# Fewer small VectorE operations in the routing and the layer norms of a tower of scan and experts

**Profile.** One profiled execution on the slowest core, in us unless ns is written; L12 is line 12 of the kernel. 1 busy time (PEld: TensorE's weight loads), 2 busy tenths in 40 slices (PEclk: granted clock), 3 DMA queues, 4 the chain that ended last, 5 costly groups with the idle time before them and its releaser, 6 DMA issues.

```text
span 917.4 us, 17822 instructions
## 1 busy us (share of the span) xinstructions
PE 708.5 (77%) x5348; PEld 455.5 (50%) x5349; DVE 591.2 (64%) x1148; ACT 472.4 (51%) x791; POOL 499.8 (54%) x428
## 2 busy tenths in 40 slices
PE   3143688776868669587785778799999999999992
PEld 1011132232413324133241556688888888888882
DVE  5999979788696886968879263665543333333330
ACT  3243345655456464554643817367755555555550
POOL 3377788766968878787796306342222323222222
PEclk9995677787877777768797888989999999999997
DMA  6999501001121121211202113355532333232322
GB/s 209 298 297 297 143 24 57 26 12 58 48 64 42 36 76 41 64 43 35 64 24 62 47 58 86 91 144 146 152 61 48 48 49 52 47 52 47 47 23 23
DMA packets 63984, 74.30 MB, mean 81 GB/s; under 512 B 5895, under 2 KB 57646, under 8 KB 63664
## 3 DMA queue, kind: packets, MB, share of 16 engines
q1 hardware_dynamic: 51632, 57.90, 21.9%
q0 software_dynamic: 12288, 15.58, 10.1%
HBM read 31.44 MB, written 43.52 MB: 82 GB/s over the span
## 4 chain that ended last, share of the span: by engine, by line
PE 58%; DVE 14%; ACT 9%; issue 6%; POOL 0%; DMA 0%; POOLq 0%; ACTq 0%; DVEq 0%
PE bank L1800 6%; PE bank L1802 6%; PE bank L1801 6%; PE ybank L1719 6%; DVE weights L1232 4%; PE pre L1732 4%; PE pre L1824 3%; PE pre L1826 3%; PE pre L1825 3%; PE ybank L1824 3%; PE ybank L1825 3%; PE ybank L1826 3%; PE bank L1661 2%; ACT arena L874 2%; PE bank L1700 2%
## 5 line engine op out<-in xcount | busy, mean ns | idle before, releaser
L772 POOL DMA_INDIRECT out<-arena x64 | 102.8, 1607 | 226.8 <-DVE arena L1531 197.4
L750 POOL TENSOR_TENSOR weights<-weights,arena 128x512 f32<-128x512 f32 x128 | 184.8, 1445 | 45.5 <-DVE weights L1238 30.2
L1800 PE MATMUL bank<-arena,weights 128*128 128x256 f16 x512 | 141.9, 277 | 14.9 <-issue 7.3
L945 ACT ACTIVATE arena<-bank 128x512 f32<-128x512 f32 x128 | 76.4, 597 | 131.9 <-PE bank L1802 126.9
L1512 DVE SCALAR_TENSOR_TENSOR arena<-arena 128x512 f16<-128x512 f32 x128 | 87.4, 690 | 85.6 <-ACT arena L949 85.3
L1801 PE MATMUL bank<-arena,weights 128*128 128x256 f16 x512 | 141.3, 276 | 0.0
L1802 PE MATMUL bank<-arena,weights 128*128 128x256 f16 x512 | 140.9, 275 | 0.0
L874 ACT ACTIVATE arena<-bank 128x504 f32<-128x504 f32 x100 | 59.4, 594 | 128.4 <-PE bank L1661 125.4
L1661 PE MATMUL bank<-arena 64*128 64x256 f16 x256 | 61.1, 328 | 54.3 <-DVE arena L1155 15.2
L1719 PE MATMUL ybank<-weights,sel 128*32 128x512 f32 x512 | 98.7, 857 | 0.0
L726 POOL TENSOR_TENSOR weights<-weights,arena 128x504 f32<-128x504 f32 x55 | 70.7, 1285 | 49.1 <-DVE weights L1232 47.3
(11 more groups left out here) (285 smaller groups left out, 1602.3 us busy)
## 6 DMA issues: line engine op xcount, KB each, us to landing
dispatch_rows<-weights SPq DMA_DIRECT2D x18, 1192.5 KB, 16.3
arena<-in_w SPq DMA_DIRECT2D x64, 256.0 KB, 3.3
arena<-dispatch_rows SPq DMA_DIRECT2D x33, 265.0 KB, 2.9
out<-rows SPq DMA_DIRECT2D x8, 512.0 KB, 3.2
weights<-in_a_log SPq DMA_DIRECT2D x1, 2048.0 KB, 10.5
weights<-level_scratch SPq DMA_DIRECT2D x1, 1024.0 KB, 5.6
out<-arena POOLq DMA_INDIRECT x64, 3.8
weights<-in_w_inT SPq DMA_DIRECT2D x2, 256.0 KB, 2.9
```

What stands on the lines that cost most here:

```text
L750: g.tensor_tensor(pair, pair, c_sb[c % 2].unsqueeze(1).to_broadcast([P, 2, PAIRS]), ALU.mult).then_inc(odd_p, 1)
L772: g.indirect_dma_start(out=out, out_offset=bass.IndirectOffsetOnAxis(tok_i[s][:, k:k + 1], 0), in_=y_sb[s][:, k, :], in_offset=None, compu ...
L1800: mm(o, wh, x_T[s][:, 0, c, :], start=(c == 0), stop=False)
```

**Old kernel.**

| what | value |
|---|---|
| time, median of 3 runs | 914.47 us (914.23 to 916.13) |
| time of the profiled execution, its span | 919.17 us, 917.4 us |
| TensorE busy | 708.5 us (77%) |
| VectorE busy | 591.2 us (64%), 1148 instructions |
| GpSimd busy | 499.8 us (54%) |
| ScalarE busy | 472.4 us (51%), 791 instructions |
| mean granted TensorE clock | 0.862 |
| chain that ended last, by engine | PE 58%, DVE 14%, ACT 9%, issue 6% |

**Task.**

```python
h = level_emb[levels] * SCALE
h = h + attn(_layernorm(h), ...)      # selective scan over 128 steps, then a layer norm:
    # (pre - mu) * rsqrt(var + LN_EPS) * gamma + beta
h = h + ffn(_layernorm(h), router_w, w1, w2)

# in ffn, with N tokens, E = 8 experts, K = 2, C = int(1.25 * N / E * K)
logits = x_flat @ router_w.T
top_v, top_i = top_k(softmax(logits), K)
top_v = top_v / sum(top_v)
for k in range(K):
    onehot = one_hot(top_i[:, k], E)
    pos = take(cumsum(onehot, axis=0), top_i[:, k]) - 1    # place of the token in its expert
    keep = pos < C
    slot = where(keep, top_i[:, k] * C + pos, E * C)       # where its row is sent
    # y = gelu(expert_in @ w1) @ w2, gathered back and weighted by top_v * keep
```

**Patch.** The small constant under the root of both layer norms is no longer added by VectorE: ScalarE reads the variances in `mv` and takes the constant as the bias of its root. ScalarE also copies the logits out of PSUM. The token numbers in the payload are written by an iota of GpSimd ahead of a chunk's first `send`, in place of an addition and a conversion on VectorE. TensorE adds up the counts of earlier tiles and the totals in PSUM with 8 small matrix products in place of 2, so `place` has 9 operations in 7 steps where it had 17 in 12. VectorE now frees the count bank with its second reading of it, one routing step later. The lists of tiles read `seen` under its new shape.

```diff
-        def count_bank(cp):
-            return item_bank("N", cp, 0)[:, 0:2 * P].rearrange("p (k f) -> p k f", k=2)[:, :, 0:TILES * 2 * NE]
+        def places_bank(cp):
+            return item_bank("N", cp, 0)[:, 0:TILES * 2 * NE].rearrange("p (j f) -> p j f", j=TILES)
+
+        def totals_bank(cp):
+            return item_bank("N", cp, 0)[:, P:P + 2 * NE]
...
                 if j == 0 and k == 0:
                     pool.wait_ge(route_done, cp + 1)
                     pool.wait_ge(rows_init, 16 * (2 * INIT_PARTS + 1))
+                    wait(pool, scattered[cp % 2], 16 * 2 * TILES * (cp // 2))
+                    g.iota(payload[cp % 2][:, :, XW - 1:XW].bitcast(i32), pattern=[[P, TILES], [0, 1]], base=cp * CHUNK,
+                           channel_multiplier=1).then_inc(ids_ready, 1)
+                    pool.wait_ge(ids_ready, cp + 1)
...
                 if q == A_STD1:
                     act.wait_ge(var1, cp + 1)
-                    A(nrm[:, 1, :], nrm[:, 0, :], ACT.Sqrt).then_inc(std1, 1)
+                    A(nrm[:, 1, :], mv[:, :, 1], ACT.Sqrt, bias=eps_c[:, :]).then_inc(std1, 1)
                 if q == A_STD2:
                     act.wait_ge(var2, cp + 1)
-                    A(nrm[:, 1, :], nrm[:, 0, :], ACT.Sqrt).then_inc(std2, 1)
+                    A(nrm[:, 1, :], mv[:, :, 1], ACT.Sqrt, bias=eps_c[:, :]).then_inc(std2, 1)
...
+                if q == A_LOGITS:
+                    act.wait_ge(b_ready, b_at["L", cp, 0] + 1)
+                    wait(act, hot_ready, cp)
+                    A(lg[:, :, :], logit_bank(cp), ACT.Copy).then_inc(logit_taken, 1)
...
-            def aggregate():
+            def aggregate(ready):
                 after()
 
                 done(v.tensor_copy(carried[:, :], bn6[:, 0, 0:1]))
                 for j in range(TILES):
-                    done(v.bn_aggr(mv[:, j, :], bn6[:, j, :]))
-
-            def variance(ready):
-                after()
-                v.tensor_scalar(nrm[:, 0, :], mv[:, :, 1], EPS, None, ALU.add).then_inc(ready, 1)
...
-                    dve.wait_ge(b_ready, b_at["L", cp, 0] + 1)
-                    v.tensor_copy(lg[:, :, :], logit_bank(cp)).then_inc(logit_taken, 1)
-                    return
-                if i == 1:
                     dve.wait_ge(logit_taken, cp + 1)
-                after()
-                if i < 4:
-                    first_max(lg[:, :, :], 0, i - 1)
+                else:
+                    after()
+                if i < 3:
+                    first_max(lg[:, :, :], 0, i)
+                elif i == 3:
+                    done(first_max(lg[:, :, :], 0, 3))
                 elif i == 4:
-                    done(first_max(lg[:, :, :], 0, 3))
-                elif i == 5:
                     done(v.scalar_tensor_tensor(lg2[:, :, :], hot[:, :, 0, :], -1.0e30, lg[:, :, :], ALU.mult, ALU.add))
-                elif i < 9:
-                    first_max(lg2[:, :, :], 1, i - 6)
+                elif i < 8:
+                    first_max(lg2[:, :, :], 1, i - 5)
+                elif i == 8:
+                    first_max(lg2[:, :, :], 1, 3).then_inc(hot_ready, 1)
                 elif i == 9:
-                    first_max(lg2[:, :, :], 1, 3).then_inc(hot_ready, 1)
-                elif i == 10:
 
                     dve.wait_ge(hot_ready, cp + 1)
                     done(v.tensor_tensor(top[:, 2, :], top[:, 0, :], top[:, 1, :], ALU.subtract))
                     done(v.tensor_tensor(dif[:, :, :], hot[:, :, 0, :], hot[:, :, 1, :], ALU.subtract))
-                elif i == 11:
+                else:
                     done(v.tensor_tensor(payload[cp % 2][:, :, HID:HID + NE], dif[:, :, :],
                                          top[:, 2, :].unsqueeze(2).to_broadcast([P, TILES, NE]), ALU.mult))
-                    done(v.tensor_scalar(tok_f[:, :], tok_f[:, :], float(CHUNK), None, ALU.add))
-                else:
-                    done(v.tensor_copy(payload[cp % 2][:, :, XW - 1:XW].bitcast(i32), tok_f[:, :].unsqueeze(2)))
-
-            CHOOSE_STEPS, PLACE_STEPS = 13, 12
+
+            CHOOSE_STEPS, PLACE_STEPS = 11, 7
 
             def place(cp, i):
                 flat = "p j k e -> p j (k e)"
+                pairs = [P, TILES, 2, NE]
                 if i == 0:
                     dve.wait_ge(b_ready, b_at["N", cp, 0] + 1)
-                    v.tensor_copy(counts[:, :, :], count_bank(cp)).then_inc(cnt_taken, 1)
+                    wait(dve, cnt_taken, cp)
+                    done(v.tensor_tensor(pos[:, :, :, :].rearrange(flat), places_bank(cp),
+                                         seen[:, :].unsqueeze(1).to_broadcast([P, TILES, 2 * NE]), ALU.add))
                     return
+                after()
                 if i == 1:
-                    dve.wait_ge(cnt_taken, cp + 1)
-                after()
-                if i < 5:
-                    done(v.tensor_tensor(seen[:, i, :], counts[:, 1, (i - 1) * 2 * NE:i * 2 * NE], seen[:, i - 1, :],
+                    v.tensor_tensor(seen[:, :], totals_bank(cp), seen[:, :], ALU.add).then_inc(cnt_taken, 1)
+                    done(v.scalar_tensor_tensor(slot[:, :, :], pos[:, :, 1, :], float(CAP),
+                                                row_base[:, :].unsqueeze(1).to_broadcast([P, TILES, NE]), ALU.min, ALU.add))
+                    done(v.tensor_scalar(drop[:, :, :, :].rearrange(flat), pos[:, :, :, :].rearrange(flat), float(CAP), DROP,
+                                         ALU.is_gt, ALU.mult))
+                elif i == 2:
+                    done(v.scalar_tensor_tensor(slot[:, :, :], pos[:, :, 0, :], float(CAP), slot[:, :, :], ALU.min, ALU.add))
+                elif i == 3:
+                    done(v.tensor_tensor(drop[:, :, :, :], drop[:, :, :, :], slot[:, :, :].unsqueeze(2).to_broadcast(pairs),
                                          ALU.add))
+                elif i == 4:
+                    done(v.tensor_tensor(mul1[:, :, :, :].rearrange(flat), hot[:, :, :, :].rearrange(flat),
+                                         drop[:, :, :, :].rearrange(flat), ALU.mult))
                 elif i == 5:
-
-                    done(v.tensor_tensor(pos[:, :, :, :].rearrange(flat),
-                                         counts[:, 0, :].rearrange("p (j f) -> p j f", j=TILES), seen[:, 0:TILES, :], ALU.add))
-                elif i == 6:
-                    done(v.tensor_copy(seen[:, 0, :], seen[:, TILES, :]))
-                    done(v.tensor_scalar(kept[:, :, :, :].rearrange(flat), pos[:, :, :, :].rearrange(flat), float(CAP),
-                                         None, ALU.min))
-                    done(v.tensor_tensor(mul2[:, :, :, :].rearrange(flat), hot[:, :, :, :].rearrange(flat),
-                                         pos[:, :, :, :].rearrange(flat), ALU.mult))
-                elif i == 7:
-                    done(v.tensor_tensor(slot[:, :, :], kept[:, :, 0, :], kept[:, :, 1, :], ALU.add))
-                    done(v.tensor_reduce(red2[:, :, :], mul2[:, :, :, :], AX.X, ALU.add))
-                elif i == 8:
-                    done(v.tensor_tensor(slot[:, :, :], slot[:, :, :],
-                                         row_base[:, :].unsqueeze(1).to_broadcast([P, TILES, NE]), ALU.add))
-                    done(v.tensor_scalar(drop[:, :, :], red2[:, :, :], float(CAP), DROP, ALU.is_gt, ALU.mult))
-                elif i == 9:
-                    for k in range(2):
-                        done(v.tensor_tensor(mul1[:, :, k, :], hot[:, :, k, :], slot[:, :, :], ALU.mult))
-                elif i == 10:
                     done(v.tensor_reduce(red1[:, :, :], mul1[:, :, :, :], AX.X, ALU.add))
                 else:
 
-                    v.tensor_tensor(slot_i[cp % 2][:, :, :], red1[:, :, :], drop[:, :, :], ALU.add).then_inc(route_done, 1)
+                    v.tensor_copy(slot_i[cp % 2][:, :, :], red1[:, :, :]).then_inc(route_done, 1)
                     dve.wait_ge(route_done, cp + 1)
...
                 oh = hot[:, :, :, :].rearrange("p j k e -> p (j k e)")
-                mm(count_bank(cp)[:, 0, :], tri[:, :], oh, start=True, stop=True)
-                mm(count_bank(cp)[:, 1, :], ones[:, :], oh, start=True, stop=True).then_inc(b_ready, 1)
+                F = 2 * NE
+                places, totals = item_bank("N", cp, 0)[:, 0:TILES * F], totals_bank(cp)
+                mm(places, tri[:, :], oh, start=True, stop=False)
+                for j in range(1, TILES):
+                    mm(places[:, j * F:], ones[:, :], oh[:, 0:(TILES - j) * F], start=False, stop=(j == TILES - 1))
+                for j in range(TILES):
+                    last = mm(totals, ones[:, :], oh[:, j * F:(j + 1) * F], start=(j == 0), stop=(j == TILES - 1))
+                last.then_inc(b_ready, 1)
```

More of the change, by code:

```diff
@@ L224, in program @@
         nrm = sb("nrm", [P, 4, TILES])
-        carried = sb("carried", [P, 1])
+        carried, eps_c = sb("carried", [P, 1]), sb("eps_c", [P, 1])
         ident = sb("ident", [P, P])
@@ L237, in program @@
```

(41 more changed lines are left out.)

**Predicted.** In the scan phase no engine is full; a chain of waits alternating between VectorE and TensorE with ScalarE bounds it. 2.1 us per chunk, 15 us over seven, about 1 in the last, taken as 15.5 off: 899 us, between 889 and 911.

**After the run.** New time over old: 0.9897, so faster.

The kernel after takes 905.81 us, the median of 12 runs (898.68 to 912.04), against 914.57 us for the kernel before (12 runs, 913.12 to 919.51). The ratio is 0.9897, 95% interval 0.9875 to 0.9919, so the gain is 8.8 us by the medians. The profiled executions differ by more, 919.17 against 906.84 us, since that of before lies 4.6 us above its median: lengths out of these two traces say where the time went, and the medians how much it was.

A forecast was written before the change was run, and what follows sets the result against it.

The forecast's parts named there:

- about 30 us were counted: VectorE beside GpSimd: operations removed, 4.3 us per chunk, 30 us over seven chunks, not all of it on the path.
- The term for the conversion: End of the choice of experts: removing the token numbers' conversion saves VectorE 1.1 us per chunk, on the path.
- a quarter of its saving: `place`, where TensorE and ScalarE hold the chain: of its 2 us per chunk a quarter counts, 0.5 us.
- six more small matrix products: TensorE, counts for `place`: about 0.4 us per chunk, set against the gain with an iota, a copy and a later-freed bank.
- about 2 us per chunk: VectorE's stretch of the chain: conversion, first guard and logits copy together save this much on the path.
- the 20 to 25 that the prediction read: Scan phase: us of a chunk of about 56 us in which the chain of waits runs through VectorE.
- 2.1 were forecast: Scan phase, net gain in us per chunk: 2.0 + 0.5 - 0.4, 15 us over seven chunks.
- 1 us for the last: Last chunk: a gain of about 1 us, beside 15 us over the seven others.
- The strongest way to the other side: Stalls move to the next operation, VectorE and TensorE wait about 0.8 us per chunk: 921 us; slower had chance 0.06.

**Why the prediction was right in its direction and too large.**

Forecast were 899 us, between 889 and 911; measured were 905.8 us, inside the range, with 8.8 us gained where 15.5 were forecast. That VectorE would be relieved by far more than the kernel gains was right: about 30 us were counted, 28 measured.

**The main cause of the outcome is the conversion of the token numbers, which left the end of the choice of experts.** There VectorE alone holds the kernel: between 317 and 321 us of the trace before, TensorE works 0.11 us and VectorE 3.96 us. In six of the eight chunks the conversion took 1.27 to 1.28 us there; in the last two, without a product of GpSimd beside it, 0.17 us. With the token numbers alone written by GpSimd the kernel took 906.28 us against 915.24 us (ratio 0.9919, interval 0.9893 to 0.9945). With the conversion kept on VectorE but moved into the last steps of the computation of the places, it took 907.66 us against 914.92 us (ratio 0.9929). The whole change gave 0.9897. So 0.7 of the 1.0% was to be had without taking any operation off an engine. What the other parts add on top of the token numbers is 2 us by the ratios, and the intervals overlap.

**Why the conversion was dear.** Most of its 1.27 us is waiting: without GpSimd beside it the same operation takes 0.17 us. In the trace before, GpSimd's product of 512 columns starts at 373.84 us, the conversion at 373.86 us, and both last 1.27 us. Moved, the conversion starts at 323.72 us, GpSimd's next product at 323.77 us, and the conversion is done in 0.16 us. The Trainium skill says so in "SBUF — State Buffer", section "Who interferes with whom": a cast on VectorE can take the port pair that it shares with GpSimd, whoever issues first keeps it for a whole instruction, and the other blocks. The two starts and lengths above agree with it.

**The term for the conversion was right.** The prediction read about 1.1 us per chunk, in seven chunks, out of the rows (the mean of six of 1.27 and one of 0.17 us) and put it on the path, by a chain of waits that ran through VectorE there. Six chunks times 1.27 us and the small addition of 0.15 us beside it are 8.5 us; measured were 7.4 us by the ratio.

**That the computation of the places is not on the path was right.** The prediction counted a quarter of its saving, 0.5 us per chunk, and charged 0.4 us for six more small matrix products, 0.1 us in all. With the new computation of the places alone VectorE was busy 13 us less and the ratio was 0.9997 (0.9981 to 1.0013), with which 0.1 us per chunk agrees. Neither of the two terms was measured by itself.

**The term that was too large is "about 2 us per chunk", carried over seven chunks, for what lies in VectorE's stretch.** It came to 14 us. With the guard, the logits copy and the token numbers changed and the old computation of the places kept, the kernel took 904.34 us against 915.24 us (ratio 0.9894, 0.9865 to 0.9923), which is 9.7 us. Beside the conversion the term took the first guard and the logits copy at their durations, some 0.9 us per chunk. The guard's first addition does lie on the chain of waits, with 0.66 us at 363.63 us, although VectorE holds that chain for 18 us of a chunk (302.78 to 320.89 us) and not for the 20 to 25 that the prediction read.

By themselves these two parts lose time: with the guard alone the kernel took 918.84 us against 915.24 us (ratio 1.006, 1.004 to 1.008), with the logits copy alone 921.58 us against 914.92 us (1.0071, 1.0052 to 1.0091). Both do shorten VectorE's stretch, from 15.3 us to 14.6 and 14.4 us in one chunk. Yet the five middle chunks took 286.6 and 286.1 us instead of 283.6. Before, these chunks last 55.5, 57.2, 55.4, 57.2 and 58.3 us; with the guard alone 55.5, 56.8, 58.2, 58.1 and 58.0, with the logits copy alone 54.9, 56.9, 58.2, 57.8 and 58.2. TensorE's granted clock over the five was 0.73 instead of 0.76, and the same 1249 products kept it busy 220.65 and 220.62 us instead of 211.38. Together with the token numbers they do not lose: beside the token numbers they bring the five chunks from 275.4 to 270.9 us, 0.9 us per chunk, and in the whole change the guard neither gains nor loses (without it the ratio to before was 0.9886, 0.9866 to 0.9907; with it 0.9897, 0.9875 to 0.9919).

**Where the rest of the expected gain went.** In the five middle chunks of the two traces it is there: 2.3 us per chunk where 2.1 were forecast. Around them it is not. From the eighth chunk's first scan to its last lie 51.2 us before and 51.1 after, and from the last scan to the list of tiles 94.0 before and 97.1 after; behind the list the kernel after takes 0.9 us longer (322.4 against 321.5), and the two others with the new computation of the places 322.4 and 322.5. So 0.1 us was gained and 4.0 lost where the prediction counted about 5 us of gain, two chunks of 2.1 us and 1 us for the last. In both stretches the granted clock is lower after. In the eighth chunk it is 0.73 against 0.86. From the last scan to the list it is 0.85 against 0.89; the windows (start:end, length, busy us of TensorE, its weight loads, VectorE, ScalarE and GpSimd, clock, DMA share, GB/s) are of before, of after, and of after without the guard:

```profile
501.90:595.90 94.00, 72.61 (x572) 57.58 (x572) 45.86 (x166) 48.69 (x80) 34.77 (x30) 0.89 0.28 75
485.60:582.70 97.10, 76.75 (x592) 59.41 (x586) 41.12 (x139) 50.88 (x85) 35.53 (x33) 0.85 0.28 74
490.10:582.70 92.60, 72.03 (x592) 56.92 (x584) 41.25 (x141) 50.16 (x84) 35.41 (x33) 0.88 0.30 77
```

The last two run the same 592 products. In all traces but that of after this stretch takes 91.6 to 94.0 us, so its 97.1 us may belong to the one execution. These are single traces, and that of before is 4.6 us above its median. Its second chunk, in which no token is routed yet, took 45.1 us, and that of after 41.3; without this 3.8 us the spans differ by 8.5 us, close to the 8.8 of the medians.

**What the lower clock costs.** The prediction held TensorE's part of a chunk fixed while VectorE's part shrank. It is not fixed: TensorE runs at either of its two levels, 1.2 or 2.4 GHz, and how many us of each a chunk gets differs between kernels and between executions. The second chunk shows the price. Its instructions are the same before and with the new computation of the places alone, since nothing of a routing lies in it:

```profile
122.02:167.14 45.12, 37.77 (x225) 13.21 (x223) 37.15 (x55) 26.77 (x46) 36.67 (x30) 0.76 0.13 42
122.22:164.06 41.84, 33.55 (x225) 12.56 (x223) 35.56 (x55) 26.75 (x46) 36.56 (x30) 0.87 0.14 45
```

At a clock of 0.76 instead of 0.87 TensorE is busy 4.2 us longer and the chunk takes 3.3 us more. In the eighth chunk TensorE is busy 4.1 us longer after than before, and behind the last scan 4.7 us longer with the guard than without it, for the same 592 products; so the clock is the likely cause there. It is not shown for them: no kernel was run that changes the clock alone, nothing tells why an edit moves it, and the five chunks with all three changes but the places took 270.9 us at the 0.76 of before.

**The strongest way to the other side** was that the stalls behind GpSimd move on and eat the gain. They do move: between 150 and 560 us, the subtraction of the two largest logits (`top`) went from 0.27 to 0.91 us on average, and the 28 operations of 512 columns with which VectorE prepares the experts' weights from 1.05 to 1.30 us. The marks of the chosen experts (`hot`) fell from 0.68 to 0.19 us and the gate weights from about 0.8 to 0.2 us. They did not eat the gain: the stretch of the choice is 12.3 us after in one chunk, 15.3 before.

**What to carry to other kernels.**

Ask for each small VectorE operation where it stands before asking what it costs: the conversion, which stood where TensorE idles, was worth nearly its whole length, and 13 us of operations beneath TensorE's work were worth nothing that could be measured. Where an operation stands does not settle it alone, since the guard and the logits copy stood in the same stretch and lost time by themselves. Where GpSimd runs long operations, a cheap operation can wait out one of them; moving it a few steps may save as much as deleting it. Test the parts of a change apart and together, because a part that shortens the bound stretch can lengthen the loop. And where one trace of before is compared with one of after, compare first a stretch that the change doesn't touch: here the second chunk alone differed by 3.8 us.

**What the runs showed of the hardware that was not expected.**

The same conversion of 4 columns took 1.27 us when GpSimd's product had begun 0.02 us earlier and 0.16 us when it was issued 0.05 us ahead of one. In all eight chunks of both kernels the length goes with whether such a product had just begun. So an offset of a few hundredths of a microsecond goes with a difference of a full one.

Taking 0.7 to 0.9 us out of VectorE's stretch, where TensorE waits, made the kernel 3.6 and 6.7 us slower. In both kernels TensorE's granted clock in the 20 us after the choice was 0.52 and 0.53, nearly all at 1.2 GHz, where before had 0.59 in the same chunk; with the token numbers changed alone the five chunks had 0.77. The Trainium skill ("TensorE: Matmul & The Clock Gate", Part 1) calls the low level the default that activity lifts. The traces agree so far as the clock is at 0.50 in the hole in which TensorE idles. But in the kernel after it is still 0.50 from 310 to 330 us, where TensorE works 15.83 of the 20 us. They do not tell why two kernels in which VectorE's stretch is shorter get the low level for longer.

The same instructions took 45.1 us in one execution and 41.8 us in another, at a granted clock of 0.76 and 0.87 (the second chunk, before and with the new computation of the places alone).

The runs of the kernel after spread over 13.4 us (898.68 to 912.04), those of before over 6.4 us (913.12 to 919.51).
